# Second batch norm of a graph layer: moments taken from PSUM, bias added to the mean, shorter bridges

**Trace summary.** One profiled execution on the slowest core, in us unless ns is written; L12 is line 12 of the kernel. 1 busy time (PEld: TensorE's weight loads), 2 busy tenths in 40 slices (PEclk: granted clock), 3 DMA queues, 4 the chain that ended last, 5 costly groups with the idle time before them and its releaser, 6 DMA issues.

```text
span 570.5 us, 9638 instructions
## 1 busy us (share of the span) xinstructions
PE 549.5 (96%) x2927; PEld 432.0 (76%) x2927; DVE 462.0 (81%) x1322; ACT 442.6 (78%) x918; POOL 162.2 (28%) x268
## 2 busy tenths in 40 slices
PE   5998999999999999999999999999989999999995
PEld 4654344888886788888888888887667878787884
DVE  6998687899768999898888777896577878778785
ACT  4998895999878878788768656576669787888883
POOL 3442403233730000000000002042456565664530
PEclk9999999999999999999999999999999999999996
DMA  7400000120000000000000000000000000000101
GB/s 239 141 2 1 1 1 1 30 120 2 2 1 0 1 1 2 0 1 1 2 0 1 1 1 2 0 1 1 1 0 21 20 28 30 18 20 20 57 26 68
DMA packets 5666, 12.30 MB, mean 22 GB/s; under 512 B 752, under 2 KB 1392, under 8 KB 5488
## 3 DMA queue, kind: packets, MB, share of 16 engines
q1 hardware_dynamic: 4896, 10.49, 5.2%
q10 hardware_dynamic: 720, 1.20, 0.6%
HBM read 7.49 MB, written 4.19 MB: 20 GB/s over the span
## 4 chain that ended last, share of the span: by engine, by line
PE 51%; DVE 8%; ACT 3%; issue 2%; POOL 1%; DVEq 0%; ACTq 0%; POOLq 0%
PE PS L1248 18%; PE PS L1257 12%; PE PS L1014 6%; PE PS L1021 4%; PE PS L1213 3%; PE PS L1189 2%; PE PS L1172 2%; PE PS L1157 2%; PE PS L1155 2%; DVE gates L992 1%; DVE ig L974 1%; DVE tstats L459 1%; PE PS L1199 1%; DVE cell L976 1%; POOL norm L485 1%
## 5 line engine op out<-in xcount | busy, mean ns | idle before, releaser
L727 ACT ACTIVATE gates<-PS,gate_bias 128x512 f32<-128x512 f32 (+1 forms) x230 | 145.6, 673 | 31.8 <-PE PS L1257 24.0
L1248 PE MATMUL PS<-h_hi,w 128*128 128x512 f32 (+1 forms) x460 | 145.4, 385 | 0.5 <-ACT gates L727 0.4
L1248 PEld LDWEIGHTS PS<-h_hi,w 128*128 128x128 f32 x460 | 86.4, 188 | 17.7 <-issue 1.2
L1248 PE MATMUL PS<-h_lo,w 128*128 128x512 f32 (+1 forms) x230 | 88.1, 383 | 0.0
L1257 PE MATMUL PS<-s_hi,w 128*128 128x512 f32 (+1 forms) x256 | 82.4, 383 | 1.0 <-DVE s_lo L996 0.8
L568 POOL TENSOR_TENSOR early<-h_hi,h_lo 128x512 f32<-128x512 f32 (+1 forms) x17 | 21.4, 1266 | 198.9 <-DVE h_lo L996 195.4
L459 DVE BATCH_NORM_STATS2 tstats<-X 128x6 f32<-128x128 f32 x256 | 55.8, 280 | 5.7 <-DMA X<-in_x 4.8
L992 DVE TENSOR_TENSOR gates<-gates 128x512 f32<-128x512 f32 (+1 forms) x66 | 44.2, 669 | 14.2 <-ACT gates L742 13.7
L1257 PEld LDWEIGHTS PS<-s_hi,w 128*128 128x128 f32 x256 | 48.1, 188 | 9.9 <-DVE s_lo L996 2.4
L441 ACT ACTIVATE st<-X,norm 128x128 f32<-128x128 f32 x114 | 48.1, 507 | 6.7 <-POOL norm L505 6.6
L742 ACT ACTIVATE gates<-cell 128x512 f32<-128x512 f32 (+1 forms) x50 | 30.6, 611 | 27.9 <-DVE cell L979 27.9
(11 more groups left out here) (134 smaller groups left out, 1148.6 us busy)
## 6 DMA issues: line engine op xcount, KB each, us to landing
X<-in_x SPq DMA_DIRECT2D x16, 256.0 KB, 4.0
out<-X SPq DMA_DIRECT2D x15, 256.0 KB, 2.0
raw_w<-in_lstm SPq DMA_DIRECT2D x1, 2048.0 KB, 7.6
mats<-in_mats ACTq DMA_DIRECT2D x1, 640.0 KB, 9.2
out<-X SPq DMA_DIRECT2D x2, 128.0 KB, 1.7
graph<-in_graph ACTq DMA_DIRECT2D x1, 192.0 KB, 4.2
rows<-in_rows ACTq DMA_DIRECT2D x1, 192.0 KB, 8.2
mats<-in_mats ACTq DMA_DIRECT2D x1, 128.0 KB, 4.7
```

What stands on the lines that cost most here:

```text
L727: nc.scalar.activation(gates[:, n % 2, gate, 0:width(p)], bank(gate, n, p), func, bias=gate_bias[:, col:col + 1]).then_inc(s(name + "_done ...
L1248: last = mm(bank(gate, n, p), wt[:, p - 1, gate, :], windows((h_hi, h_lo)[part], p, j, half, u), start=k == 0, stop=k == 2 and j == 0)
```

**Old kernel.**

- time, median of 3: 570.25 us (570.02 to 571.42)
- the profiled execution: its own time, its span: 572.29 us, 570.5 us
- granted TensorE clock, mean: 0.991
- TensorE matmul busy: 549.5 us, 96%
- DVE busy: 462.0 us, 81%
- ScalarE busy: 442.6 us, 78%
- GpSimd busy: 162.2 us, 28%
- output products of the first block (L1074): first starts at 57.9 us, last at 86.9 us
- first affine behind the second batch norm (L652): starts at 91.09 us

**Computes.**

```python
def _batchnorm(x, gamma, beta):
    mu = jnp.mean(x, axis=0)
    var = jnp.var(x, axis=0)
    return (x - mu) * jax.lax.rsqrt(var + EPS) * gamma + beta
...
agg = jnp.einsum('nm,bmd->bnd', A_hat, features)
x = agg.reshape(-1, d)
h = jax.nn.relu(_batchnorm(x @ W1.T + b1, g1, be1))      # 128 -> 256
out = h @ W2.T + b2                                      # 256 -> 128
out = _batchnorm(out, g2, be2)                           # the second batch norm
...
h = jnp.maximum(_layernorm(x, axis=-1), 0.0)
x = x + _L0_gnn_ref(h, adj, ...)
h = jnp.maximum(_layernorm(x, axis=-1), 0.0)
x = x + _L1_gnn_ref(h, adj, ...)      # two graph convolutions, then LSTMs over windows
```

**Patch.** The statistics of the second batch norm are taken from PSUM, where the products stand without the bias, ahead of the bias add of the same group. The variance is the same without the bias; `b2` is added to the mean. The bias add of the last group comes behind the step that hands the variance to GpSimd. The two bridges are one product shorter each.

```diff
--- before.py
+++ after.py
@@ -17,7 +17,7 @@
 GATE_I, GATE_F, GATE_G, GATE_O = range(4)
 EPS = 1e-5
 MASKED = 1e30
-SPIN_FIRST, SPIN_BN2, SPIN_L1 = 5, 5, 4
+SPIN_FIRST, SPIN_BN2, SPIN_L1 = 5, 4, 3
 FIRST_LATE = 12
 OUT_BANKS = (6, 7, 0, 1, 2, 3)
 AHEAD_OUT = 5
@@ -844,21 +844,27 @@
             nc.vector.tensor_copy(bg0_agg[:], PS[:, 4, 0:P])
             nc.vector.tensor_scalar(w3x[:, P:P + 2], PS[:, 5, 0:2], -1.0, None, ALU.mult).then_inc(s("setup_ps"), 1)
 
-            def out_bias(g, par):
-                dve.wait_ge(s("l0b_wb"), g + 1)
+            def out_bias(g):
                 nc.vector.tensor_scalar(group(Y2, g), PS[:, out_bank(g), :], vecs[:, V_B2:V_B2 + 1], None,
                                         ALU.add).then_inc(s("l0b_y"), 1)
 
-            def out_stats(g, par):
-                dve.wait_ge(s("l0b_y"), g + 1)
-                nc.vector.bn_stats(ystats[:, 2, bass.ds(g, 1), :], group(Y2, g)).then_inc(s("l0b_st"), 1)
-
-            each_group([(1, out_stats), (0, out_bias)])
+            def out_stats(g):
+
+                dve.wait_ge(s("l0b_wb"), g + 1)
+                nc.vector.bn_stats(ystats[:, 2, bass.ds(g, 1), :], PS[:, out_bank(g), :]).then_inc(s("l0b_st"), 1)
+
+            for g in range(NG - 1):
+                out_stats(g)
+                out_bias(g)
+            out_stats(NG - 1)
             dve.wait_ge(s("l0b_st"), NG)
             nc.vector.bn_aggr(bn[:, 2, 0:2], ystats[:, 2, :, :]).then_inc(s("bn_aggr"), 1)
             dve.wait_ge(s("bn_aggr"), 3)
             variances(HALVES, HALVES + 1, "bn2")
+            nc.vector.tensor_tensor(bn[:, 2, 0:1], bn[:, 2, 0:1], vecs[:, V_B2:V_B2 + 1], ALU.add).then_inc(s("bn2_mean"), 1)
+            out_bias(NG - 1)
             dve.wait_ge(s("bn2_rstd"), 1)
+            dve.wait_ge(s("bn2_mean"), 1)
             scale_and_shift(HALVES, HALVES + 1, V_G2, V_BE2, "bn2")
 
             def residual(ph, bank, banks=2):
```

**Forecast.** The prediction took TensorE to pace the output products and the second batch norm to be a barrier for all engines. From a gain between 0.55 and 1.4 us it took 0.95: 570.25 - 0.95 = 569.3 us, range 568.2 to 570.7.

**Effect.** New time over old: 0.9977, so close to no change.

In twelve executions of each kernel (the three of the table of before among them) the changed kernel took 569.37 us (median; 569.02 to 570.95) and the kernel before 571.53 us (570.02 to 572.00). The ratio is 0.9977, 95% interval 0.9967 to 0.9987: 0.7 to 1.9 us less. The difference of the two medians, 2.2 us, lies outside that interval: the times of both kernels fall on two levels about 1.5 us apart, and the two medians stand on different levels (see the experiments). The means, 571.18 and 569.74 us, differ by 1.4 us. The profiled execution of the changed kernel took 570.66 us, its span is 568.8 us, against 570.5 us before.

What follows compares the result with a forecast made beforehand.

Steps and rivals of the forecast that it cites:

- 0.55 us for the barrier: Second batch norm: moving the last bias add (0.75 us) under GpSimd's power takes 0.55 us off the path to the first affine.
- 0.40 us for the second bridge: Second bridge, one product (0.86 us) shorter: aggregate 1.4 us earlier in all; end gain between 0.55 and 1.4, taken as 0.95.
- The output products are paced by TensorE: Sixteen output products before the second batch norm: TensorE busy 23.79 of 24.00 us, DVE 21.35; swapping statistics and bias costs nothing.
- the term of the overhang: At the barrier, bias add (0.75 us) and mean's add (0.16) overhang DVE's 0.68 us idle time by some 0.2 us.
- The first bridge of five ended just as the affine did: Behind the last output product: the first bridge must shrink by one product, 0.86 us, for TensorE to start earlier.
- Behind the barrier the gain is kept: Layer's loop behind the second batch norm: keeps its pace on DVE, ScalarE and TensorE alike; end gain between 0.55 and 1.4 us.
- The strongest way to slower: Shorter bridges lower TensorE's granted clock: four microseconds at half rate add 4, about 573.3 us; slower by over 0.3% 0.06.

**Why the prediction was right, and where its steps missed.**

The main cause of the shorter time is the last group's bias add, which no longer stands between the last product and its statistics, with the first bridge shortened by the one product that would otherwise have hidden it: from the end of the output products to the first LSTM product the kernel took 74.50 us before and 73.72 us after, 0.78 us less. The prediction said 0.95 us less in all, 569.3 us; measured were 569.37 us and 2.2 us less by the medians, 0.7 to 1.9 us less by the interval. Its 0.95 us came near the 0.78 us shown at the batch norm because two of its terms missed in opposite directions: 0.55 us for the barrier was 0.24 too little, 0.40 us for the second bridge was 0.40 too much. That the absolute time agrees to 0.1 us is luck. Executions fall on two levels 1.5 us apart; the 570.25 us it started from was the median of three executions, two of them on the lower level, where twelve gave 571.53, and 8 of 12 of the changed kernel fell on its lower level (median 569.18). With 4 of 12 there, as for the kernel before, the median would have lain on the upper one, near 570.5 us by estimate (its upper median is 570.68).

- **The output products are paced by TensorE, and swapping statistics and bias costs nothing there.** Right. The last output product starts at 86.9 us before and 87.0 us after; statistics out of PSUM took 0.70 us, out of SBUF 0.69.
- **The barrier shrinks by 0.55 us: 0.75 of bias add, less 0.2 us by which it overhangs DVE's idle time.** The mechanism was right, and the term of the overhang was mis-sized: it is 0.0. The prediction added the recorded durations of variance, mean and bias add; but DVE's small operations with no wait between them start 0.07 us apart (88.97, 89.04, 89.11), though each lasts 0.15, so the bias add started 0.14 us behind the variance and ended at 89.85, when GpSimd's power, started at 89.21, ended at 89.78. The barrier measured 3.56 us before and 2.77 after, 0.79 less: the whole bias add, from its start to the start of the statistics behind it. The Trainium skill, "VectorE: DVE Perf Modes", section "The DRAIN you can't avoid", says that the next operation doesn't start until the pipeline is empty, and adds that an operation that is not held starts earlier. The trace agrees with the addition, at 0.07 us from start to start.
- **The first bridge of five ended just as the affine did, so it has to shrink too.** Right within 0.2 us. With the bridges put back to five and four products the gain of the stretch fell from 0.78 to 0.28 us: TensorE was in unread products until 91.6 us while the affine had started at 90.3. In the changed kernel the transposes follow 0.75 us behind the affine's start.
- **The shorter second bridge may add up to 0.86 us; half of the way between 0.55 and 1.4 was taken, 0.4 us.** This step failed. With only the first bridge shortened and the second left at four products the stretch took 73.73 us, against 73.72 with both: it is worth nothing. The reason stood in the prediction, which then hedged against it: the following normalisations come from affines, statistics and GpSimd's parameters. With the aggregate 1.5 us earlier ScalarE only waited 0.88 us for GpSimd instead.
- **Behind the barrier the gain is kept.** Right: of the 0.79 us at the barrier 0.78 arrive at the first LSTM product, and the LSTMs and the last two blocks, 397.74 us before, took 397.76.
- **The strongest way to slower, a lower granted clock, at a price of 4 us.** In the trace of the changed kernel the clock stayed at 1.00 around the batch norm. That the risk was real is shown by the same shorter bridges without the moved bias add: TensorE stood idle 0.90 us behind the first, the clock was at half for 3.4 us, and the stretch took 75.30 us, 0.80 more than before. By the granted clocks of whole executions this befell five of twelve; the other seven took as long as the kernel before. So the shorter bridges are not a gain of their own; they fit because the barrier became shorter too. The price was mis-sized: without any bridge the clock was at half for about ten microseconds and only 0.65 us were lost. The prediction doubled the time of TensorE's work as if all of it stood on the path. There, by an estimate from the windows, TensorE's work without the unread products is about half of the stretch, and at half the clock it just about fills it.
- **Not in the prediction at all: the end.** Of the 1.7 us between the two profiled spans 1.0 lies in the last ten microseconds, with the same work. There TensorE has long gaps, and its granted clock falls to half at a place that differs from trace to trace. The end took 10.9 us where the clock fell near 560.7 us, 9.9 where it fell near 563.0, and 8.9 where unread products in the gaps kept it at 1.00. It also took 8.9 us in a trace of the changed kernel with its old bridges, where nothing was done at the end and the clock happened to hold to the last product. The Trainium skill, "TensorE: Matmul & The Clock Gate", Part 1, says that a monitor sets the clock by how busy the array has been recently, and names two states, half and full rate; the traces agree, at 0.50 and 1.00. The same page says that the monitor's window runs freely, that is, not in step with the program; no run here shows that by itself, but a place that moves between executions is what it would bring.

Does the change move the end as well? In the comparison of twelve and twelve, 4 executions of the kernel before and 8 of the changed one fell on the lower of two levels about 1.5 us apart, which is why the medians differ by 2.2 us. Compared level by level the changed kernel is 0.94 us (570.12 to 569.18) and 1.06 us (571.74 to 570.68) faster. With the second bridge at four products 4 of 12 fell on the lower level (15 of 35 of the kernel before beside it), and the levels were 0.88 and 1.00 us faster. With the unread products at the end in both kernels the difference was 0.60 us by medians and 0.74 by the lower groups. The early fall of the clock doesn't explain the upper level by itself: with the unread products at the end 3 of 12 and 4 of 12 executions were still on it, at a granted clock of 0.999 to 1.000, and what put them there is open. So 0.78 us is shown for the batch norm; that the rest is more than the luck of which level an execution fell on is not shown, and the 0.1 to 0.3 us by which the levels moved further than the traces' stretch stays open.

**What to carry to other kernels.**

At a barrier count only what stands between the last input and the first output; work that every group needs can be put behind the hand-over to another engine for the last group, and if it fits into that wait it costs nothing. A filler that guards the clock has to be re-cut together with the wait that it fills: too long, it took half a microsecond of a 0.78 us gain; too short, it left the clock to chance, and the profiled execution lost 0.80 us. When two traces of one change differ, lay them over each other by landmarks before the difference is explained: here more than half of it lay where nothing was changed. A median of three executions can stand on one of two levels by chance; compare level with level.

**What the runs showed of the hardware that was not expected.**

Executions of one kernel on one chip lie on two levels 1.5 us apart (569.74 to 570.29 and 571.14 to 572.33, 15 and 20 of 35). An early fall of the granted clock in the last ten microseconds goes, by the granted clock of whole executions, with 17 of the 20; the other three, and seven of 24 executions in which unread products held the clock at 0.999 to 1.000, were on the upper level without it, for a reason that no run shows. In the traces the last stretch took 10.9 us with the clock at half from 1.2 us behind its start, 9.9 us from 4.0 us, and 8.9 us with the clock at full to the last product. An idle stretch of 0.90 us on TensorE, followed by gaps, came before the fall of the clock at the batch norm in the kernel with only its bridges shortened; in the changed one, with the first transposes starting 0.1 us behind the bridge's end, it stayed at 1.00. About ten microseconds at half the clock, with the unread products gone too, cost 0.65 us in a stretch that four engines share. DVE's one-column operations start 0.07 us apart when nothing is waited for, and 0.20 us apart when each waits for the one before (L813, L816 and L819 at 89.81, 90.00 and 90.20).
